# Linear attention's own term as an identity in the mixing matrix, router marks in storage order, new engine orders

### What does this kernel compute?

```python
x = L0_attn_x                                   # (8, 512, 128)
x = x + 0.5 * _L0_ffn_ref(_layernorm(x), ...)
x = x + _L0_attn_ref(_layernorm(x), ...)
x = x + 0.5 * _L0_ffn_ref(_layernorm(x), ...)
x = x + 0.5 * _L1_ffn_ref(_layernorm(x), ...)
x = x + _L1_attn_ref(_layernorm(x), ...)
x = x + 0.5 * _L1_ffn_ref(_layernorm(x), ...)

# _L0_attn_ref: linear attention, 16 heads of 8
q = heads(softplus(gelu(x @ q_w1.T + q_b1) @ q_w2.T + q_b2))
k = heads(softplus(gelu(x @ k_w1.T + k_b1) @ k_w2.T + k_b2))
v = heads(gelu(x @ v_w.T + v_b))
g = heads(gelu(x @ g_w.T + g_b))
z = einsum('bhcn,bhc->bhn', q, k.sum(axis=-1)) * SCALE
z = 1.0 / (z + dim)                             # dim = 128
A = einsum('bhcn,bhcm->bhnm', q, k)
out = einsum('bhnm,bhdm->bhdn', A, v) * SCALE
out = (out + v) * z[:, :, None, :]              # "+ v" is the own term
return (out.reshape(bsz, ntok, dim) * g.reshape(bsz, ntok, dim)) @ p_w.T + p_b

# _L0_ffn_ref: 24 experts, hidden 512, top 2;  _L1_ffn_ref: 8 experts, hidden 256, top 2, plus a shared expert
scores = xf @ gate_w + gate_b
top_val, top_idx = lax.top_k(scores, 2)
...
```

### Which lines change?

Behind the head mask, VectorE adds the identity to the mixing matrix. The product with v then holds v itself, and the normaliser's column sum is one larger, so 127 is added to it in place of 128. The addition of v after the product is gone, and the last operation reads the product from its PSUM bank. The bank is therefore free after that last operation. The router's marks are written with experts outermost, as they lie, and the two pick matrices are read in the turned order; before, it was the other way around. The costs of three steps in the plan's table are set anew, and the table EARLIER is replaced as a whole, which gives new orders on ScalarE, TensorE and VectorE in every round.

```diff
--- before.py
+++ after.py
@@ -257,7 +257,7 @@
         "shared1": [[(PE, 1.4, 0.2), (SC, 1.3, 0.15)]], "shared2": [[(PE, 2.3, 0.2), (VE, 0.7, 0.1)]],
         "r_soft": [[(VE, 0.6, 0.1), (SC, 1.6, 0.1)]], "r_norm": [[(VE, 0.7, 0.1)]],
         "r_top": [[(VE, 1.0 + 5 * n, 0.1)]], "r_gap": [[(VE, 0.2, 0.1), (SC, 0.25, 0.1)]],
-        "r_rank": [[(VE, 0.6 + 5.6 * n if layer is L0 else 0.74, 0.1), (PE, 0.3 + n, 0.2)]], "r_slot": [[(VE, 3.4 + 9 * n if more else 2.2 + 5 * n, 0.1)]],
+        "r_rank": [[(VE, 0.6 + 3.6 * n if layer is L0 else 0.64, 0.1), (PE, 0.3 + n, 0.2)]], "r_slot": [[(VE, 3.4 + 9 * n if more else 2.2 + 5 * n, 0.1)]],
         "r_page": [[(VE, 1.5, 0.1)]],
         "r_share": [[(VE, 0.4, 0.1)]], "r_end": [[(VE, 0.5, 0.1), (PE, 0.1, 0.2)]], "r_send": [[(VE, 0.3, 0.1)]],
         "scatter": [[(GP, 1.0 * TOP_K * tokens, 2.2)]], "gather": [[(GP, 1.0 * TOP_K * BT, 2.4)]], "add": [[(VE, 3.0, 0.1)]],
@@ -267,8 +267,8 @@
         "l2": [[(PE, (0.75 if layer.terms else 1.03) if unit == 1 else (0.8 if layer.terms else 1.17), 0.22)]], "ystore": [[(SC, 0.55, 0.15)] + copied(256)],
         "la_qk": [[(PE, 1.9, 0.2), (SC, 1.3, 0.15)]], "la_vg": [[(PE, 1.85, 0.2), (SC, 1.3, 0.15)]],
         "la_second": [[(PE, 2.8, 0.2), (VE, 1.4, 0.1)]], "la_soft": [[(SC, 3.9, 0.15), (VE, 1.4, 0.1)]],
-        "la_heads": [[(PE, 1.0, 0.2), (VE, 0.2, 0.1)]],
-        "la_mix": [[(PE, 1.1, 0.2), (VE, 2.25, 0.1), (SY, 0.45, 0.0), (DMA, 1.5, 2.0)]], "la_moved": [[(SY, 0.45, 0.0), (DMA, 1.5, 2.0)]],
+        "la_heads": [[(PE, 1.0, 0.2), (VE, 0.45, 0.1)]],
+        "la_mix": [[(PE, 1.1, 0.2), (VE, 1.6, 0.1), (SY, 0.45, 0.0), (DMA, 1.5, 2.0)]], "la_moved": [[(SY, 0.45, 0.0), (DMA, 1.5, 2.0)]],
         "la_out": [[(PE, 1.4, 0.2), (VE, 0.7, 0.1)]],
         "ca_q": [[(PE, 1.9, 0.2), (VE, 2.05, 0.1)]], "ca_k": [[(PE, 1.9, 0.2), (VE, 2.05, 0.1)]], "ca_v": [[(PE, 1.0, 0.2), (SC, 0.55, 0.15)]],
         "ca_score": [[(PE, 2.4, 0.2), (VE, 3.0, 0.1), (SC, 3.3, 0.15)]], "ca_flip": [[(PE, 1.3, 0.2), (SC, 1.5, 0.15)], [(VE, 0.2, 0.1)]],
@@ -907,7 +907,7 @@
 
 
 
-EARLIER = {(SC, "hid"): -4, (SC, "hid", 0): -4, (SC, "l1"): -0.5, (SC, "l1", 2): 3, (SC, "l1", 3): 3, (SC, "la_qk"): -1, (SC, "la_soft"): -1, (SC, "la_vg"): 1, (SC, "norm_a"): -2, (SC, "norm_a", 1): 2, (SC, "send_g"): -3, (SC, "send_g", 1): 0, (SC, "send_g", 2): -2, (SC, "send_g", 3): -4, (SC, "shared1", 2): -3, (SC, "shared1", 3): -4, (SC, "ystore"): 0.5, (SC, "ystore", 0): 2, (SC, "ystore", 2): -4, (PE, "la_heads"): -4, (PE, "la_mix"): 0, (PE, "la_qk"): -4, (PE, "r_rank"): 2, (PE, "r_rank", 0): -4, (PE, "r_rank", 2): 3, (PE, "r_rank", 3): 1, (PE, "shared1"): -4, (PE, "shared1", 2): -1, (PE, "shared1", 3): 0, (VE, "add"): -4, (VE, "add", 1): 0, (VE, "add", 2): 0, (VE, "add", 3): 3, (VE, "hid", 0): -0.5, (VE, "hid", 1): -4, (VE, "la_out"): 3, (VE, "la_second"): -4, (VE, "la_soft"): -3, (VE, "norm_a"): -2, (VE, "norm_a", 1): -0.5, (VE, "r_rank"): 0.5, (VE, "r_rank", 0): -2, (VE, "r_rank", 1): -2, (VE, "r_rank", 2): -3, (VE, "r_rank", 3): -2, (VE, "r_slot"): 2, (VE, "r_slot", 1): 1, (VE, "r_top", 1): -3, (VE, "r_top", 2): 0.5, (VE, "send_g"): 1, (VE, "send_g", 1): -2, ...}
+EARLIER = {(SC, "hid"): -2, (SC, "l1"): -4, (SC, "l1", 0): 0, (SC, "l1", 1): 1, (SC, "l1", 2): 0, (SC, "la_qk"): -4, (SC, "la_soft"): 1, (SC, "la_vg"): -2, (SC, "norm_a"): -3, (SC, "norm_a", 1): -0.5, (SC, "send_g"): -2, (SC, "send_g", 1): -3, (SC, "send_g", 2): -4, (SC, "send_g", 3): 0, (SC, "shared1"): -4, (SC, "shared1", 3): 2, (SC, "ystore"): -1, (SC, "ystore", 0): -0.5, (SC, "ystore", 1): 2, (SC, "ystore", 2): -1, (SC, "ystore", 3): 0, (PE, "la_mix"): 2, (PE, "la_out"): -4, (PE, "la_qk"): -2, (PE, "la_second"): -0.5, (PE, "la_vg"): 0.5, (PE, "r_rank"): -3, (PE, "r_rank", 1): -1, (PE, "r_rank", 2): 0.5, (PE, "shared1", 2): 0, (PE, "shared1", 3): 1, (VE, "add"): 2, (VE, "add", 2): -2, (VE, "add", 3): 3, (VE, "hid", 0): -3, (VE, "la_mix"): 1, (VE, "la_out"): -4, (VE, "la_second"): -1, (VE, "la_soft"): 0.5, (VE, "norm_a", 1): 1, (VE, "r_rank", 1): -1, (VE, "r_rank", 3): 0.5, (VE, "r_slot"): 2, (VE, "r_slot", 2): -4, (VE, "r_slot", 3): 0, (VE, "r_top"): 0.5, (VE, "r_top", 0): 0, (VE, "r_top", 2): 2, (VE, "send_g", 1): -4, (VE, "send_g", 2): -3, (VE, "send_g", 3): 0.5, ...}
 
 
 FIRST = -10
@@ -1282,7 +1282,7 @@
         attn_sized = signals("attn_sized", VE, la_second=2)
         soft_done = signals("soft_done", VE, la_soft=2)
         masked = signals("masked", VE, la_heads=1)
-        mixed = signals("mixed", VE, la_mix=2)
+        mixed = signals("mixed", VE, la_mix=1)
         gated = signals("gated", VE, la_mix=1)
         rope_part = signals("rope_part", VE, ca_q=2, ca_k=2)
         roped = signals("roped", VE, ca_q=1, ca_k=1)
@@ -1334,7 +1334,7 @@
             if kind == "la_heads":
                 return masked[s].after(ev)
             if kind == "la_mix":
-                return mixed[s].after(ev, 1 - j)
+                return (mixed if j else gated)[s].after(ev)
             if kind in ("ca_q", "ca_k"):
                 return rope_part[s].after(ev, j)
             if kind == "ca_v":
@@ -2138,7 +2138,7 @@
                 else:
                     v.wait_ge(*paged[ev.s].after(Ev("r_page", ev.s, ev.p, ev.i - 1)))
                     v.do.tensor_copy(mark[:, :, 0], pages_of(ev)[0][7])
-                then(v.do.tensor_tensor(mark[:, :, 1:].rearrange("p e t -> p t e"), O[0], O[1], ALU.add))
+                then(v.do.tensor_tensor(mark[:, :, 1:], *(pick.rearrange("p t e -> p e t") for pick in O), ALU.add))
                 m = v.do.tensor_tensor_scan(total.rearrange(flat), hcol(carry_of(ev.p)), mark.rearrange(flat), 0.0, ALU.mult, ALU.add)
                 m.then_inc(counted[ev.s].sem, 1)
 
@@ -2289,21 +2289,20 @@
                 v.wait_ge(*attn_made[ev.s].after(ev))
                 v.wait_ge(const_loaded, 16)
                 v.wait_ge(*soft_done[ev.s].after(Ev("la_soft", *ev[1:])))
-                v.do.tensor_tensor(mix[:, 0:D], bank_of(ev)[:, 0:D], ccol("heads"), ALU.mult).then_inc(masked[ev.s].sem, 1)
+                then(v.do.tensor_tensor(mix[:, 0:D], bank_of(ev)[:, 0:D], ccol("heads"), ALU.mult))
+                v.do.tensor_tensor(mix[:, 0:D], mix[:, 0:D], ccol("ident"), ALU.add).then_inc(masked[ev.s].sem, 1)
 
             def linear_mix(ev):
-                (_, o, vt, gt), small = set_of(ev, ev.i)
+                (_, o, _, gt), small = set_of(ev, ev.i)
                 z1, z2 = small[:, 0:1], small[:, 1:2]
                 v.wait_ge(*attn_made[ev.s].after(ev, 0))
-                v.do.tensor_scalar(z1, bank_of(ev, 1)[:, 0:1], float(D), None, ALU.add).then_inc(mixed[ev.s].sem, 1)
-                v.wait_ge(*mixed[ev.s].after(ev, 0))
+                v.do.tensor_scalar(z1, bank_of(ev, 1)[:, 0:1], float(D - 1), None, ALU.add).then_inc(mixed[ev.s].sem, 1)
+                v.wait_ge(*mixed[ev.s].after(ev))
                 then(v.do.reciprocal(z2, z1))
                 v.wait_ge(*attn_made[ev.s].after(ev, 1))
-                v.do.tensor_tensor(vt, bank_of(ev, 0)[:, :], vt, ALU.add).then_inc(mixed[ev.s].sem, 1)
-                v.wait_ge(*mixed[ev.s].after(ev, 1))
                 v.wait_ge(*attn_gelu[ev.s].after(Ev("la_vg", *ev[1:])))
                 split = "p (a c) -> p a c"
-                m = v.do.scalar_tensor_tensor(o.rearrange("p (c a) -> p a c", a=SEQ // HEADS), vt.rearrange(split, c=HEADS), z2,
+                m = v.do.scalar_tensor_tensor(o.rearrange("p (c a) -> p a c", a=SEQ // HEADS), bank_of(ev, 0)[:, :].rearrange(split, c=HEADS), z2,
                                               gt.rearrange(split, c=HEADS), ALU.mult, ALU.mult)
                 m.then_inc(gated[ev.s].sem, 1)
 
```

(2 more changed lines are left out.)

### Where does the old version spend its time?

One profiled execution on the slowest core, in us unless ns is written; L12 is line 12 of the kernel. 1 busy time (PEld: TensorE's weight loads), 2 busy tenths in 40 slices (PEclk: granted clock), 3 DMA queues, 4 the chain that ended last, 5 costly groups with the idle time before them and its releaser, 6 DMA issues.

```text
span 1020.4 us, 25527 instructions
## 1 busy us (share of the span) xinstructions
PE 832.6 (82%) x9499; PEld 710.5 (70%) x9499; DVE 654.1 (64%) x2256; ACT 636.9 (62%) x1196; POOL 496.5 (49%) x519
## 2 busy tenths in 40 slices
PE   5898999979984476999888987875899977997940
PEld 2446899967883254999887887753778756787940
DVE  6786874575775686887467832599568756773112
ACT  5377788877873376888786853544566545563420
POOL 0272271470007745045472277777434774077766
PEclk9798999999987687999999999899899989998975
DMA  9687974542324115695564469452644353355872
GB/s 312 227 284 198 270 156 120 122 96 62 75 54 122 51 50 100 143 187 118 130 131 91 87 146 204 118 102 59 122 107 98 94 124 86 68 129 126 187 150 75
DMA packets 245719, 132.23 MB, mean 130 GB/s; under 512 B 163488, under 2 KB 223840, under 8 KB 245600
## 3 DMA queue, kind: packets, MB, share of 16 engines
q1 hardware_dynamic: 229216, 97.01, 41.2%
q0 software_dynamic: 16384, 33.59, 12.3%
HBM read 40.09 MB, written 56.89 MB: 95 GB/s over the span
## 4 chain that ended last, share of the span: by engine, by line
PE 40%; POOL 16%; DVE 16%; issue 12%; DMA 9%; ACT 6%; SPq 0%; POOLq 0%; ACTq 0%; DVEq 0%
POOL got L2474 9%; POOL rows L2454 7%; PE bank L1672 5%; PE bank L1674 4%; PE bank L1673 4%; PE bank L1701 4%; PE bank L1536 4%; DMA got<-y_l,slot_index 4%; DMA turned<-rows 3%; PE bank L1711 3%; PE bank L1707 3%; PE bank L1706 3%; DVE x_res L2268 2%; DVE hid L2009 2%; DVE norm L2022 1%
## 5 line engine op out<-in xcount | busy, mean ns | idle before, releaser
L2454 POOL DMA_INDIRECT rows<-rows_sent,slot_index x192 | 187.9, 979 | 308.7 <-issue 133.9
L2474 POOL DMA_INDIRECT got<-y_l,slot_index x256 | 245.7, 960 | 181.0 <-issue 70.7
L1672 PE MATMUL bank<-turned,first_high_l 128*128 128x128 f16 x1248 | 235.0, 226 | 60.2 <-DMA turned<-rows 36.5
L1673 PE MATMUL bank<-turned,first_high_l 128*128 128x128 f16 x1248 | 234.7, 225 | 0.0
L1674 PE MATMUL bank<-turned,first_low_l 128*128 128x128 f16 x1248 | 234.4, 225 | 0.0
L2009 DVE SCALAR_TENSOR_TENSOR hid<-bank,hid 128x512 f16<-128x512 f32 x220 | 145.1, 685 | 72.9 <-ACT hid L1903 71.5
L2268 DVE SCALAR_TENSOR_TENSOR x_res<-got,share,x_res 128x128 f32<-128x128 f32 x256 | 78.3, 349 | 165.4 <-DMA got<-y_l,slot_index 162.8
L1672 PEld LDWEIGHTS bank<-turned,first_high_l 128*128 x1248 | 126.5, 101 | 70.6 <-issue 70.2
L1896 ACT ACTIVATE bank<-bank 128x512 f32<-128x512 f32 x220 | 128.6, 589 | 52.1 <-PE bank L1674 48.5
L1903 ACT ACTIVATE hid<-bank 128x512 f16<-128x512 f32 x220 | 128.7, 597 | 15.2 <-PE bank L1711 10.9
L1673 PEld LDWEIGHTS bank<-turned,first_high_l 128*128 x1248 | 126.5, 101 | 3.3 <-issue 2.0
(11 more groups left out here) (285 smaller groups left out, 1677.0 us busy)
## 6 DMA issues: line engine op xcount, KB each, us to landing
y_l<-y SPq DMA_DIRECT2D x92, 256.0 KB
rows<-own SPq DMA_DIRECT2D x14, 512.0 KB, 6.0
got<-in_w_dram SPq DMA_DIRECT2D x27, 256.0 KB, 3.7
hid<-in_w_dram SPq DMA_DIRECT2D x25, 256.0 KB, 3.7
got<-y_l,slot_index POOLq DMA_INDIRECT x256
rows<-rows_sent,slot_index POOLq DMA_INDIRECT x192
y_l<-y SPq DMA_DIRECT2D x12, 192.0 KB
x_res<-in_x_dram SPq DMA_DIRECT2D x8, 256.0 KB, 4.4
```

Source lines behind the costliest of these rows:

```text
L1672: t.do.matmul(out, cut_of(high[c], e), xh, start=True, stop=False)
L1673: t.do.matmul(out, cut_of(high[c], e), xl, start=False, stop=False)
L2454: d = g.do.indirect_dma_start(rows_dram[s], at, rows[:, 2 * D * i:2 * D * i + 2 * D], None)
L2474: d = g.do.indirect_dma_start(got_mem[slot][:, col:col + D], None, y_dram[layer][s][layer.team(ev.i)], at)
```

### How fast was the old version?

| | |
|---|---|
| median of three runs | 1018.83 us (1018.17 to 1020.88) |
| profiled execution, its own time | 1021.76 us |
| its span | 1020.4 us |
| TensorE busy | 832.6 us (82%) |
| VectorE busy | 654.1 us (64%) |
| ScalarE busy | 636.9 us (62%) |
| GpSimd busy | 496.5 us (49%) |
| DMA moved | 132.23 MB, mean 130 GB/s |

### Did it help?

Slower: a run takes 1.0% more time than it did.

| | before | after |
|---|---|---|
| median of 19 runs each | 1018.83 us (1011.37 to 1021.89) | 1028.59 us (1021.33 to 1036.28) |
| ratio to before, 95% interval | | 1.010 (1.0075 to 1.0125) |
| profiled execution, its own time | 1021.76 us | 1025.42 us |
| its span | 1020.4 us | 1024.1 us |

The change makes the kernel 1.0% slower, about 10 us. The two profiled executions are only 3.7 us apart: that of before lies at the long end of its runs, that of after in the shorter half of its own. So a profile is read here for where time goes, and the size is taken from the timed runs.

A forecast was written before the change was run, and what follows sets the result against it. It held that no single engine bounds the kernel (TensorE busy 82%, VectorE 64%) and that only TensorE's thin stretches move the end. 1018.8 less 2.5 (arithmetic) less 2 (new orders) gives 1014 us, range 1001 to 1026.

The forecast's parts named there:

- The arithmetic: VectorE's additions and marks: about 7 us of its 654 us given up, counted as 2.5 us at the end.
- Single prices: VectorE operations: 0.29 us per added 128x128 identity, 0.65 us estimated per f32 operation with two operands read turned.
- The new orders: ScalarE, TensorE and VectorE reordered: the larger, unsure term, counted as 2 us of gain with wide spread either way.
- the thin stretch between 300 and 400 us: TensorE holds 60.9 us of work there at clock 0.78; filling one tenth of its 39 us idle is 4 us.
- strongest way to the other side: Layer change: routing or additions behind VectorE expert work, late scatters and gathers, TensorE idles 8 us more, 1025 us; slower 0.25.

### Why was the prediction wrong?

**Outcome.** It forecast 1014 us, with 1001 to 1026 as range and 0.58 for faster; the kernel takes 1028.59 us and is 1.0% slower. The main cause is one item in the new order of SyncE, the engine that issues the copies. The transposing copy with the router rows of one batch stands behind a fetch that waits for a scatter; it is ready at 727.8 us and leaves at 738.9, and TensorE idles 7.0 us for it, with a granted clock of 0.66 over the 10 us around the wait. With that one copy put back ahead of the fetch, and nothing else changed, the kernel took 1019.42 us, 0.9994 of before (0.9972 to 1.0016).

**The arithmetic: in line with the forecast.** It forecast about 7 us less work on VectorE and 2.5 us at the end. With the old orders and the new arithmetic VectorE was busy 6.4 us less, and the kernel took 0.9984 of before, 1.6 us less (interval from 3.9 less to 0.7 more). That fits 2.5 us, and no gain at all fits it too. Single prices held: 0.29 us for the added identity, 608 ns for the write of the marks where 650 was estimated. Contiguous, such an f32 operation takes 357 ns, with one operand read in the turned order 508, with both, and an f16 result, 608, and the old turned f16 write took 1013. The Trainium skill, "SBUF — State Buffer", section "Door 1: The DMA port swizzle", says that each access crossing to a new 16-byte line costs extra. The direction agrees. In this trace the old form with its turned write takes 1013 ns and the new one with two turned reads 608.

**The new orders: the step that failed.** The prediction said "I count 2 us of gain", from filling the thin stretch between 300 and 400 us. That stretch did not fill: 57.3 us of TensorE work instead of 60.9. The new orders with the old arithmetic took 1.0109 of before, 11 us more (7 to 16 by its interval). The term looked at one thin stretch and at no queue: that a copy could stand ready behind a late wait in SyncE's order was not among its costs. The sum 2.5 + 2 of gain became 1.6 of gain and 11 of loss.

**What it looked at.** It named the orders of ScalarE, TensorE and VectorE, which the table EARLIER shifts. The plan derives SyncE's and GpSimd's orders from the same run, so they change as well, and the loss that was found lay there, in SyncE's. Its strongest way to the other side, 8 us of TensorE idle and 1025 us, had the size of the idle time nearly right, 8 us against 7.0, by luck, for it had the place wrong: it looked for routing behind expert work on VectorE at a layer change.

**Why the plan did not see it.** In the plan the fetch's scatter ends at 691 us and the copy is issued right behind the fetch, at 695, so there the fetch costs the copy almost nothing. The plan prices a scatter of 16 copies at 16 us; on the chip that scatter takes 20.5 (715.7 to 736.2 us), and GpSimd's items, back to back for long stretches, drift until it ends 45 us behind its planned time. The rows are ready before the scatter ends, by 8.4 us, and two items that met in the plan no longer do. For the choice between the two tables the plan's own end was 951.7 us against 953.4, each with its own costs: a difference of 2 us in a model that is some 70 us from the chip. And that end is touchy: with the new costs and the old table the plan ends at 1033.0 us, though no step costs over 1 us more or less by them.

**From 7 us idle to 11 us of time.** The idle time alone doesn't make up the 11 us. In the profiles the stretch around it is 6 to 9 us longer with the wait (59.1 to 60.0 us against 51.0 and 53.1). The clock is a small part of that: when TensorE resumes at 742.3 us it is granted 0.50 (1.2 GHz, the lower of its two levels), its 128x128 matmuls start 107 ns apart where they start 55 ns apart at 734 us, and the clock is back at 1.00 from 746. Some 3 us of work at half the pace cost about 1.5 us, an estimate from these rows. What makes up the rest wasn't traced; by the intervals of the timed runs the 11 us may be 7 to 14.

**What stays open.** From the gather behind this stretch to the last one the kernels with new orders need 244 to 245 us, the old ones 239.4 and 242.3. An earlier output of stream 0's experts (1.0107 of before) and three items taken from behind additions on VectorE (245.0 us still) did not bring it back: with each, TensorE or GpSimd waited for something else. Which item sets it wasn't found. One suspect was not run by itself: GpSimd's new order puts a scatter of stream 1 ahead of two gathers of stream 0. In the five profiles with that order GpSimd stands still for 42.1 to 42.3 us ahead of the scatter, in the two with the old one 32.4 and 35.5 us ahead of a gather.

### What carries over to other kernels?

Where every engine runs a fixed order, look at each item that waits for a slow engine and ask what stands behind it in the same queue, in the queues that only issue copies too; one ready copy behind one late wait cost 1% here. When a whole table of priorities is replaced, compare the orders of all engines, those that it doesn't name included, and don't trust a gain of the planner that is far below the planner's own error. A wait in a profile is a suspect and not yet a cause: of the waits of 5 to 7 us in this kernel's last 300 us, taking one away gave back about 11 us, and taking away three others besides gave nothing more.

### What did the runs show of the hardware?

SyncE's queue holds back copies that are ready while its head waits: SyncE waits 9.0 us for the scatter, and TensorE idles 7.0 us, until the copy behind it has landed. With the copy ahead, SyncE waited 8.5 us for the same scatter, and that cost TensorE nothing. The Trainium skill, "DMA: Bandwidth & Descriptors", section "Issuing engines are not separate DMA queues", says that issuing from several engines saves only the time of issuing, which is usually small. The copies' issues here are indeed short, about 1.3 us each, but the waits between them stand in the same queue, and this one item's place was worth about 11 us. No run here issued the copy from another engine.

A turned f16 write of 128x192 takes 1013 ns and two turned f32 reads with a straight write 608; reading one operand of the mixing step from PSUM instead of SBUF made no difference behind a turned write (1109 and 1116 ns).

The first scatter starts at 42.5 to 48.9 us in the eight profiles, whose work up to there hardly differs; the one that started latest also has the longest span, 1033.5 us. A single profile against a single profile can so be several us off before the part under study begins.
